# Decoder layer on one core: W_qkv loaded in three parts, first norms on VectorE, mask products and a Gram product moved

## The chip, the cores and the metric

The kernel runs on one core of a Trainium2 chip. The metric is the device time of one execution in microseconds. The engines of the core are TensorE (PE in the profile), VectorE (DVE), ScalarE (ACT), GpSimd (POOL) and SyncE (SP), which here only issues DMAs. They run their own instruction lists in order and meet at semaphores.

## The reference

A decoder layer of three residual blocks over x of 16 x 128 tokens x 256 features, in float32. What matters here is the first block and one product of the second:

```
x = x + attn(layernorm(x), W_qkv, b_qkv, W_out, b_out)      # 16 heads of 16, causal windows of 64
x = x + xattn(layernorm(x), ctx, Wh, ...)                   # scores = (x Wh)(ctx Wh)^T, so Wh Wh^T appears
x = x + ffn(layernorm(x), W_up, W_down, W_gate, W_expert)

qkv = x @ W_qkv + b_qkv                                     # W_qkv is 256 x 768: Q, K, V of 256 columns each
scores = where(causal, q k^T, -inf) * 0.25;  attn = softmax(scores) @ v
```

## The kernel before

The 16 sequences are worked in 8 chunks of 2 (TPC = 2), 256 tokens a chunk. A matrix product is made of three: high part by high part, high by low and low by high, each operand being split into a rounded copy (`_hi`, made by ScalarE or GpSimd) and the rest (`_lo`, made by a subtraction).

**A chunk's first block.** VectorE takes the norm's statistics (`norm1_stats`: bn_stats L775, bn_aggr L778). GpSimd makes ve and rs = (var + eps)^-0.5 (L294, L296) and in `norm1(c)` the normalized rows hn (L304). TensorE turns hn (`turn`, L1155), ScalarE copies the result out as hT_hi (`hT_out`, L461), VectorE makes hT_lo (`hT_split`, L790). TensorE makes K, then Q (`features`, L1169, 12 matmuls each) and V (`tokens`, L1183, 12). Scores go into four banks u_bank in which the mask already lies; VectorE takes row maxima and differences (`soften`, L801 and L803), ScalarE the exponentials (L484); TensorE turns the probabilities (L1217) and multiplies by the values (L1232); VectorE divides (L821, L823).

**Order.** All orders are written out by hand, with semaphores. Before the loop, chunk 0 is brought up to its scores' operands and chunk 1 up to its turned rows. Then pass i (`attention(i)`, i from 0 to 6) does the scores of chunk i, features of chunk i + 1 and the turn of chunk i + 2. After the loop come chunk 7, the second block's rest and the third block.

**Start.** SP issues, in order: x chunk 0, the whole W_qkv, x chunk 1, the mask, the first two weight matrices ("wag"), x chunks 2 to 7. ScalarE issues first_sb (identity and biases) and const_sb (biases, decay, Wh and its transpose). TensorE runs 26 products of zeros (`stay_awake(WAKE)`, L1296), then waits for hn. ScalarE and VectorE split W_qkv by columns in the order K, Q, V, each behind one semaphore ld_wqkv (L542, L878). TensorE makes K, Q, V of chunk 0, then the mask product (L1192) once into c_bank (copied by ScalarE as mask_full, to be laid again later) and once into each u_bank, then turns chunk 1. GpSimd between the two norms fills constants and, once const_sb is there, bv_two; later it splits the wag weights (L333, L335) and adds the output bias to x (L311).

**Gram product.** Wh^T Wh per head (4 matmuls, L1332) goes into g_bank[0] in pass 0, behind the turn of chunk 2; ScalarE copies it as gram_sb. In pass 1 the K features wait for that copy, because they write the same bank.

Of the kernel before, what the change touches and what calls it, by code (L numbers as in the profile page):

```python
# [5 lines left out]
ALU = mybir.AluOpType  # L6
ACT = mybir.ActivationFunctionType
# [5 lines left out]
P = 128  # L13
# [8 lines left out]
def bass_decoder_layer_kernel(nc, x, ctx_in, first_in, w_qkv, const_in, weights_in, mask_in, out):  # L22
# [18 lines left out]
    with ExitStack() as ctx:  # L41
# [54 lines left out]
        rs1, rs2 = (sb(f"rs{n}", [P, TPC]) for n in (1, 2))  # L96
        ve1, ve2 = (sb(f"ve{n}", [P, TPC]) for n in (1, 2))
# [60 lines left out]
        def part_of(packed, first, width):  # L158
# [17 lines left out]
        ld_x0, ld_x1, ld_x, ld_ctx_all, ld_first, ld_wqkv, ld_mask, ld_const, ld_wag, ld_w = map(  # L176
            sem, "ld_x0 ld_x1 ld_x ld_ctx_all ld_first ld_wqkv ld_mask ld_const ld_wag ld_w".split())
# [19 lines left out]
        ag1, pe1, ps1, hn_sb, xb_sb = map(sem, "ag1 pe1 ps1 hn_sb xb_sb".split())  # L197
# [36 lines left out]
        WAKE = 26  # L234
# [4 lines left out]
        def _(sp):  # L239
            sp.dma_start(tiles(x_all[:, 0, :]), x_dram[:, 0]).then_inc(ld_x0, 16)  # L240
            sp.dma_start(wqkv_raw[:, :, :], w_qkv.rearrange("(k p) n -> p k n", p=P)).then_inc(ld_wqkv, 16)
            sp.dma_start(tiles(x_all[:, 1, :]), x_dram[:, 1]).then_inc(ld_x1, 16)
            sp.dma_start(mask_sb[:, :], mask_in).then_inc(ld_mask, 16)
            sp.dma_start(w_raw[:, 0:2 * W2], weights_in[:, 0:2 * W2]).then_inc(ld_wag, 16)
            sp.dma_start(x_all[:, 2:NC, :].rearrange("p c (t d) -> p c t d", t=TPC), x_dram[:, 2:NC]).then_inc(ld_x, 16)
# [38 lines left out]
        def _(pool):  # L284
# [13 lines left out]
            def norm1(c):  # L298
                rsqrt(c, mv1, ve1, rs1, ag1, pe1, ps1, ln_eps)
                pool.wait_ge(ps1, c + 1)  # L300
                if c > 0:
                    pool.wait_ge(hT_ps, c)
                for t in range(TPC):
                    pool.tensor_scalar(hn[:, t, :], x_all[:, c, t * D:(t + 1) * D], mv1[:, t, 0:1], rs1[:, t:t + 1],  # L304
                                       ALU.subtract, ALU.mult).then_inc(hn_sb, 1)
# [150 lines left out]
        def _(act):  # L456
            act.dma_start(first_sb[:, :], first_in).then_inc(ld_first, 16)
            act.dma_start(const_sb[:, :], const_in).then_inc(ld_const, 16)
# [38 lines left out]
            def attention(i):  # L497
                exps(i, 0)
                k_out(i + 1, g_bank[0])
                exps(i, 1)  # L500
                probsT_out(i, 0)
                exps(i, 2)
                q_out(i + 1, g_bank[0])
                probsT_out(i, 1)
                exps(i, 3)
                probsT_out(i, 2)
                probsT_out(i, 3)
                if i + 2 < NC:
                    hT_out(i + 2, u_bank[0])
                if i == 0:  # L510
                    act.wait_ge(gram_ps, 1)
                    act.activation(gram_sb[:, :, :], halves(g_bank[0], KT * P), ACT.Copy).then_inc(gram_sb_done, 1)
# [27 lines left out]
            act.wait_ge(ld_wqkv, 16)  # L540
            for m in (1, 0, 2):
                act.activation(wqkv[0][:, :, m * D:(m + 1) * D], wqkv_raw[:, :, m * D:(m + 1) * D],  # L542
                               ACT.Copy).then_inc(wqkv_hi, 1)
                if m == 0:
                    hT_out(0, g_bank[0])
# [5 lines left out]
            act.wait_ge(mask_ps, 1)  # L551
            act.activation(mask_full[:, :], c_bank[:, :], ACT.Copy).then_inc(mask_full_sb, 1)
            act.wait_ge(mask_full_sb, 1)
# [218 lines left out]
        def _(dve):  # L772
# [71 lines left out]
            def attention(i):  # L844
                for j in range(3):
                    soften(i, j)
                if i == 0:
                    dve.wait_ge(ld_x, 16)
# [13 lines left out]
                for t in range(TPC):  # L862
                    dve.wait_ge(pv_ps, TPC * i + t + 1)
                    att_out(i, t, O_BANKS[t])
                if i + 3 < NC:
                    norm1_stats(i + 3)
                dve.wait_ge(attT_hi, i + 1)
                lo_of(o_bank, attT, attT_lo)

            norm1_stats(0)  # L870
# [3 lines left out]
            dve.wait_ge(ld_wqkv, 16)  # L874
            for n, m in enumerate((1, 0, 2)):
                dve.wait_ge(wqkv_hi, n + 1)
                at = slice(m * D, (m + 1) * D)
                dve.tensor_tensor(wqkv[1][:, :, at], wqkv_raw[:, :, at], wqkv[0][:, :, at].bitcast(F32),  # L878
                                  ALU.subtract).then_inc(wqkv_lo, 1)
# [270 lines left out]
        def _(pe):  # L1150
# [142 lines left out]
            def stay_awake(products):  # L1293

                for _ in range(products):
                    pe.matmul(c_bank[:, 0:KT * P], zeros[:, 0:P], zeros[:, 0:KT * P], start=True, stop=True,  # L1296
                              skip_group_check=True)

            def attention(i):
# [6 lines left out]
                elif i == 1:  # L1306
                    pe.wait_ge(gram_sb_done, 1)
                features(g_bank[0], wqkv, D, hT, k_ps, (hT_lo, i + 2))
                if i > 0:
# [285 lines left out]
```

## Time and profile before

| | us |
|---|---|
| median of 3 runs | 215.48 (215.34 to 216.08) |
| the profiled execution | 214.92 |
| its span, first to last instruction | 213.1 |
| mean granted TensorE clock | 0.982 |
| PE busy | 200.3 (94%) |
| DVE busy | 159.6 (75%) |
| ACT busy | 134.8 (63%) |
| POOL busy | 97.9 (46%) |

The profiled execution is one of several and lies 0.56 us below the median. Matmuls overlap, so the duration of one is longer than its share of a row. The granted clock is a share of 2.4 GHz; 0.50 is 1.2 GHz.

### The profile page before, as it was taken

The page shows a single profiled execution, that of the slowest core. Times are in us where ns is not written, and L with a number is a line of the kernel's source. Part 1 is how long each engine was busy: PE and PEld are TensorE (multiplying, and loading weights), DVE is VectorE, ACT ScalarE, POOL GpSimd, SP SyncE. Part 2 cuts the span into 40 slices and gives each one's busy share as a digit, 9 for nine tenths or more (in the row PEclk, how much of TensorE's full clock was granted, in tenths as well). Part 3 has the DMA queues.
Part 4 walks back from the last instruction along what each step waited for, and adds up shares of the span by engine and source line. Part 5 has one row for each costly group of instructions (what it writes and reads, how often), then busy time and mean ns, then how long its engine had stood idle before and what let it go on. Part 6 is the DMA issues. An engine that isn't in the chain of part 4 may idle for free.

```text
span 213.1 us, 5988 instructions
## 1 busy us (share of the span) xinstructions
PE 200.3 (94%) x2417; PEld 190.3 (89%) x2417; DVE 159.6 (75%) x403; ACT 134.8 (63%) x268; POOL 97.9 (46%) x172
## 2 busy tenths in 40 slices
PE   7299879899999999999999999999999999999992
PEld 6197768799999999999998999999989999999992
DVE  1255939967868799799697697463699899998664
ACT  2343874775784866957958684243898877575530
POOL 1959686609319129069001001104579475764420
PEclk9769999999999999999999999999999999999999
DMA  6961859211120221121112200000000011020112
GB/s 208 383 195 29 249 144 321 57 24 41 38 50 19 44 59 23 35 55 39 38 39 44 42 15 3 3 0 0 0 3 2 0 52 49 0 86 18 51 52 98
DMA packets 13645, 13.89 MB, mean 65 GB/s; under 512 B 1841, under 2 KB 11953, under 8 KB 13489
## 3 DMA queue, kind: packets, MB, share of 16 engines
q1 hardware_dynamic: 13328, 12.78, 20.8%
q10 hardware_dynamic: 288, 0.73, 1.0%
q8 instruction: 19, 0.31, 0.7%
q14 instruction: 10, 0.07, 0.1%
HBM read 7.34 MB, written 2.10 MB: 44 GB/s over the span
## 4 chain that ended last, share of the span: by engine, by line
PE 83%; DVE 7%; POOL 3%; ACT 2%; DMA 2%; issue 1%; DVEq 1%; POOLq 0%; ACTq 0%
PE g_bank L1183 16%; PE g_bank L1169 12%; PE u_bank L1169 8%; PE u_bank L1155 6%; PE u_bank L1217 5%; PE c_bank L1183 4%; PE c_bank L1265 4%; PE g_bank L1232 4%; PE o_bank L1232 4%; PE u_bank L1208 3%; PE u_bank L1183 3%; PE g_bank L1252 2%; POOL hn L304 2%; DVE rowmax L801 2%; PE o_bank L1183 2%; DVE probs L803 2%
## 5 line engine op out<-in xcount | busy, mean ns | idle before, releaser
L294 POOL TENSOR_TENSOR ve<-mv,ln_eps 128x2 f32<-128x2 f32 x16 | 3.1, 195 | 74.0 <-DVE mv L778 73.8
L484 ACT ACTIVATE probs<-probs 128x512 f32<-128x512 f32 x32 | 20.2, 631 | 17.5 <-DVE probs L803 17.0
L803 DVE TENSOR_TENSOR probs<-u_bank,rowmax 128x512 f32<-128x512 f32 x32 | 22.1, 692 | 1.1
L801 DVE TENSOR_REDUCE rowmax<-u_bank 128x8 f32<-128x512 f32 x32 | 21.7, 677 | 1.2 <-PE u_bank L1208 0.9
L492 ACT ACTIVATE probsT<-u_bank 128x512 f32<-128x512 f32 x32 | 18.5, 595 | 4.7 <-PE u_bank L1217 4.7
L1217 PE MATMUL u_bank<-first_sb,probs 128*128 128x128 f32 x128 | 18.7, 275 | 2.0 <-ACT probs L484 2.0
L304 POOL TENSOR_SCALAR hn<-x_all,mv,rs 128x256 f32<-128x256 f32 x16 | 19.5, 1224 | 0.8
L1217 PEld LDWEIGHTS u_bank<-first_sb,probs 128*128 128x128 f32 x128 | 14.4, 141 | 3.0 <-ACT probs L484 2.7
L488 ACT ACTIVATE u_bank<-mask_full 128x512 f32<-128x512 f32 x28 | 15.2, 615 | 0.0
L775 DVE BATCH_NORM_STATS2 bn<-x_all 128x6 f32<-128x256 f32 x32 | 12.0, 416 | 4.3 <-DMA x_all<-in_x_dram 4.0
L382 POOL TENSOR_TENSOR x_all<-x_all,wqkv_raw 128x512 f32<-128x512 f32 x7 | 9.4, 1337 | 11.5 <-DVE x_all L932 6.7
L1169 PE MATMUL g_bank<-hT_hi,wqkv_hi 128*128 128x256 f32 x64 | 12.4, 319 | 0.8 <-ACT hT_hi L461 0.8
L296 POOL TENSOR_TENSOR rs<-ve,minus_half 128x2 f32<-128x2 f32 x16 | 11.2, 703 | 1.3
L790 DVE TENSOR_TENSOR hT_lo<-u_bank,hT_hi 128x512 fp32r<-128x512 f32 x7 | 4.8, 692 | 9.3 <-ACT hT_hi L461 9.3
L311 POOL TENSOR_TENSOR x_all<-x_all,const_sb 128x256 f32<-128x256 f32 x16 | 11.4, 737 | 0.5
L1169 PEld LDWEIGHTS g_bank<-hT_hi,wqkv_hi 128*128 128x128 f32 x64 | 9.4, 206 | 1.8 <-issue 1.5
L1169 PE MATMUL g_bank<-hT_hi,wqkv_lo 128*128 128x256 f32 x64 | 10.6, 290 | 0.0
L1169 PE MATMUL g_bank<-hT_lo,wqkv_hi 128*128 128x256 f32 x64 | 10.6, 289 | 0.0
L1208 PE MATMUL u_bank<-k_two,qT 32*64 32x128 f32 x512 | 9.7, 278 | 0.0
L470 ACT ACTIVATE kT<-g_bank,first_sb 128x256 f32<-128x256 f32 x16 | 6.7, 468 | 4.3 <-PE g_bank L1169 4.3
L1169 PEld LDWEIGHTS g_bank<-hT_hi,wqkv_lo 128*128 128x128 f32 x64 | 9.3, 200 | 0.0
L1169 PEld LDWEIGHTS g_bank<-hT_lo,wqkv_hi 128*128 128x128 f32 x64 | 9.1, 197 | 0.0
(280 smaller groups left out, 609.5 us busy)
## 6 DMA issues: line engine op xcount, KB each, us to landing
v_pairs<-v_tok SPq DMA_DIRECT2D x32, 68.0 KB, 2.5
v_all<-in_ctx_dram SPq DMA_DIRECT2D x1, 2048.0 KB, 10.5
k_two<-kT SPq DMA_DIRECT2D x56, 32.0 KB, 2.0
out_dram<-x_all SPq DMA_DIRECT2D x7, 256.0 KB, 2.1
x_all<-in_x_dram SPq DMA_DIRECT2D x1, 1536.0 KB, 11.2
w_raw<-in_weights_dram SPq DMA_DIRECT2D x1, 1032.0 KB, 6.0
wqkv_raw<-in_w_qkv_dram SPq DMA_DIRECT2D x1, 768.0 KB, 6.8
const_sb<-in_const_dram ACTq DMA_DIRECT2D x1, 642.0 KB, 5.7
```

Source lines behind the costliest of these rows:

```text
L304: pool.tensor_scalar(hn[:, t, :], x_all[:, c, t * D:(t + 1) * D], mv1[:, t, 0:1], rs1[:, t:t + 1], ALU.subtract, ALU.mult).then_inc(hn_sb, 1)
L484: act.activation(p[:, :, :, :], p[:, :, :, :], ACT.Exp, scale=ATT_SCALE).then_inc(exp_sb, 1)
L488: act.activation(u_bank[j][:, :], mask_full[:, :], ACT.Copy).then_inc(mask_laid, 1)
L492: act.activation(probsT[j][:, :], u_bank[j][:, :], ACT.Copy).then_inc(pT_sb, 1)
L801: dve.tensor_reduce(rowmax[:, j, :], bank, AX_X, ALU.max).then_inc(max_sb, 1)
L803: dve.tensor_tensor(probs[j][:, :, :, :].rearrange("p u h k -> p (u h) k"), bank, rowmax[:, j, :].unsqueeze(2).broadcast_to([P, TPC * KT * ...
L1155: last = pe.matmul(bank[:, k * TOK + t * P:k * TOK + t * P + P], src[:, t, k * P:(k + 1) * P], ident, start=(k == t == 0), stop=True, is_t ...
L1169: last = pe.matmul(bank[:, f * TOK:(f + 1) * TOK], w[wn][:, k, col + f * P:col + (f + 1) * P], srcT[sn][:, k, :], start=(f == wn == sn == ...
L1183: last = pe.matmul(bank[:, at:at + width], srcT[sn][:, k, t * P:(t + 1) * P], w[wn][:, k, col:col + width], start=(at == sn == wn == k == ...
L1208: last = pe.matmul(u_bank[j][WINDOW * w:WINDOW * (w + 1), (t * KT + k) * P:(t * KT + k + 1) * P], qT[rows, k, at:at + WINDOW], k_two[rows, ...
L1217: last = pe.matmul(u_bank[j][:, u * P:(u + 1) * P], probs[j][:, u, :, :].rearrange("p h k -> p (h k)"), ident, start=(u == 0), stop=True, ...
L1232: last = pe.matmul(bank[WINDOW * w:WINDOW * (w + 1), pair * 2 * VW:(pair + 1) * 2 * VW], probsT[j][:, at:at + WINDOW], v_pairs[:, t, w, :, ...
```

## The change

W_qkv is loaded in three DMAs, by columns, K's first, with a semaphore for each, and each part is split as it lands. const_sb goes from ScalarE's queue to SP's, behind x chunk 1; the mask goes from SP's queue to ScalarE's; x chunk 2 gets a load of its own. hn of chunks 0 and 1 is made by VectorE. For the other chunks GpSimd makes minus the mean (neg1) and then adds and multiplies where it subtracted and multiplied. The five mask products stand ahead of the first turn on TensorE, 21 zero products stand before them in place of 26, and 5 follow the turn, in o_bank. GpSimd's two memsets of v_tok and v_pairs stand ahead of its part of norm 0. The Gram product goes into c_bank, behind the K features of pass 0.

```diff
         @block.sync
             sp.dma_start(tiles(x_all[:, 0, :]), x_dram[:, 0]).then_inc(ld_x0, 16)
-            sp.dma_start(wqkv_raw[:, :, :], w_qkv.rearrange("(k p) n -> p k n", p=P)).then_inc(ld_wqkv, 16)
+            w_dram = w_qkv.rearrange("(k p) n -> p k n", p=P)
+            for m, landed in ((1, ld_wk), (0, ld_wq), (2, ld_wv)):
+                at = slice(m * D, (m + 1) * D)
+                sp.dma_start(wqkv_raw[:, :, at], w_dram[:, :, at]).then_inc(landed, 16)
             sp.dma_start(tiles(x_all[:, 1, :]), x_dram[:, 1]).then_inc(ld_x1, 16)
-            sp.dma_start(mask_sb[:, :], mask_in).then_inc(ld_mask, 16)
+            sp.dma_start(const_sb[:, :], const_in).then_inc(ld_const, 16)
+            sp.dma_start(tiles(x_all[:, 2, :]), x_dram[:, 2]).then_inc(ld_x2, 16)
             sp.dma_start(w_raw[:, 0:2 * W2], weights_in[:, 0:2 * W2]).then_inc(ld_wag, 16)
-            sp.dma_start(x_all[:, 2:NC, :].rearrange("p c (t d) -> p c t d", t=TPC), x_dram[:, 2:NC]).then_inc(ld_x, 16)
+            sp.dma_start(x_all[:, 3:NC, :].rearrange("p c (t d) -> p c t d", t=TPC), x_dram[:, 3:NC]).then_inc(ld_x, 16)
...
             def norm1(c):                                   # GpSimd
                 rsqrt(c, mv1, ve1, rs1, ag1, pe1, ps1, ln_eps)
+                if c < 2:
+                    return
+                pool.tensor_tensor(neg1[:, :], mv1[:, :, 0], minus_one[:, :], ALU.mult).then_inc(nm1, 1)
                 pool.wait_ge(ps1, c + 1)
-                if c > 0:
-                    pool.wait_ge(hT_ps, c)
+                pool.wait_ge(nm1, c - 1)
+                pool.wait_ge(hT_ps, c)
                 for t in range(TPC):
-                    pool.tensor_scalar(hn[:, t, :], x_all[:, c, t * D:(t + 1) * D], mv1[:, t, 0:1], rs1[:, t:t + 1],
-                                       ALU.subtract, ALU.mult).then_inc(hn_sb, 1)
+                    pool.tensor_scalar(hn[:, t, :], x_all[:, c, t * D:(t + 1) * D], neg1[:, t:t + 1], rs1[:, t:t + 1],
+                                       ALU.add, ALU.mult).then_inc(hn_sb, 1)
...
-            norm1(0)
             pool.memset(v_tok[:, :, :, :, DH:VW], 1.0).then_inc(pool_const, 1)
             pool.memset(v_pairs[:, :, :, :, :, :], 0.0).then_inc(pool_const, 1)
+            norm1(0)
+            norm1(1)
             pool.wait_ge(ld_const, 16)
             for t in range(TPC):
                 pool.tensor_copy(bv_two[:, t * D:(t + 1) * D], bv_sb).then_inc(bv_twice, 1)
-            norm1(1)
...
             act.dma_start(first_sb[:, :], first_in).then_inc(ld_first, 16)      # ScalarE
-            act.dma_start(const_sb[:, :], const_in).then_inc(ld_const, 16)
+            act.dma_start(mask_sb[:, :], mask_in).then_inc(ld_mask, 16)
...
-            for m in (1, 0, 2):
-                act.activation(wqkv[0][:, :, m * D:(m + 1) * D], ...).then_inc(wqkv_hi, 1)
-                if m == 0:
-                    hT_out(0, g_bank[0])
+            wqkv_part(1, ld_wk)
+            wqkv_part(0, ld_wq)
+            act.wait_ge(mask_ps, 1)
+            act.activation(mask_full[:, :], c_bank[:, :], ACT.Copy).then_inc(mask_full_sb, 1)
+            act.wait_ge(mask_full_sb, 1)
+            hT_out(0, g_bank[0])
+            wqkv_part(2, ld_wv)
...
             norm1_stats(0)                                  # VectorE
...
-            dve.wait_ge(ld_wqkv, 16)
-            for n, m in enumerate((1, 0, 2)):
-                dve.wait_ge(wqkv_hi, n + 1)
-                ...
-                if m == 0:
-                    hT_split(0, g_bank[0])
+            wqkv_part(0, 1, ld_wk)
+            norm1(0)
             dve.wait_ge(ld_x1, 16)
             norm1_stats(1)
+            hT_split(0, g_bank[0])
+            wqkv_part(1, 0, ld_wq)
+            wqkv_part(2, 2, ld_wv)
+            dve.wait_ge(hT_ps, 1)
+            norm1(1)
...
             stay_awake(WAKE)                                # TensorE; WAKE = 21, was 26
+            pe.wait_ge(ld_mask, 16)
+            mask_product(c_bank).then_inc(mask_ps, 1)
+            for j in range(NU):
+                mask_product(u_bank[j])
             pe.wait_ge(ld_first, 16)
             pe.wait_ge(hn_sb, TPC)
             turn(g_bank[0], hn, hT_ps)
+            stay_awake(FILL, o_bank)                        # FILL = 5
             pe.wait_ge(wqkv_hi, 1)
...
             tokens(both(o_bank), hT, wqkv, D, 2 * D, v_ps)
-            pe.wait_ge(ld_mask, 16)
-            mask_product(c_bank).then_inc(mask_ps, 1)
-            for j in range(NU):
-                mask_product(u_bank[j])
...
                 features(g_bank[0], wqkv, D, hT, k_ps, (hT_lo, i + 2))          # in attention(i)
+                if i == 0:
+                    pe.wait_ge(ld_const, 16)
+                    pe.wait_ge(mask_full_sb, 1)
+                    for h in range(KT):
+                        mm = pe.matmul(c_bank[:, h * P:(h + 1) * P], whT_sb[:, h, :], whT_sb[:, h, :],
+                                       start=True, stop=True)
+                    mm.then_inc(gram_ps, 1)
...
                     turn(u_bank[0], hn, hT_ps)
-                if i == 0:
-                    pe.wait_ge(ld_const, 16)
-                    pe.wait_ge(q_sb, 2)
-                    for h in range(KT):
-                        mm = pe.matmul(g_bank[0][:, h * P:(h + 1) * P], whT_sb[:, h, :], whT_sb[:, h, :],
-                                       start=True, stop=True)
-                    mm.then_inc(gram_ps, 1)
-                else:
+                if i > 0:
```

## Rows read from the trace of the kernel before

**Rows 1.** The chain that ended last: start us, us, what.
```profile
0.72 3.26 DMA x_all<-in_x_dram
...
5.51 0.72 POOL rs L296
...
6.32 2.44 POOL hn L304 x2
...
8.90 1.10 PE g_bank L1155 x4
...
10.77 4.71 PE g_bank L1169 x24
15.47 1.40 PE o_bank L1183 x12
16.87 0.23 PE c_bank L1192
17.11 0.86 PE u_bank L1192 x4
17.97 0.45 PE g_bank L1155 x4
...
25.94 2.44 POOL hn L304 x2
...
28.43 0.66 PE u_bank L1155 x4
29.09 0.45 PE g_bank L1332 x4
...
50.70 1.43 PE g_bank L1169 x12
```

**Rows 2.** The page: shares of the whole chain by engine.
```profile
PE 83%; DVE 7%; POOL 3%; ACT 2%; DMA 2%; issue 1%; DVEq 1%; POOLq 0%; ACTq 0%
```

**Rows 3.** Windows: stretch, length, busy time by engine, clock, DMA share, GB/s.
```profile
5.60:7.60 2.00, 0.00 (x0) 0.00 (x0) 0.00 (x0) 0.00 (x0) 1.90 (x3) 1.00 1.02 391
7.60:8.90 1.30, 0.00 (x1) 0.03 (x1) 0.08 (x1) 0.82 (x2) 1.30 (x3) 0.50 1.09 388
...
14.40:14.60 0.20, 0.20 (x3) 0.20 (x3) 0.00 (x0) 0.17 (x2) 0.20 (x1) 0.91 0.00 0
...
27.40:28.40 1.00, 0.05 (x1) 0.00 (x0) 0.00 (x0) 0.60 (x1) 0.98 (x1) 1.00 0.19 40
```

**Rows 4.** The timeline: start us, us, instruction, and idle time before it.
```profile
1.09 4.51 PE L1296 MATMUL c_bank<-zeros 128*128 128x256 bf16 x26 [1.09 <-POOL zeros L285]
...
8.08 1.15 ACT L542 ACTIVATE wqkv_hi<-wqkv_raw 128x512 fp32r<-128x512 f32 x2 [4.93 <-DMA wqkv_raw<-in_w_qkv_dram]
8.82 1.29 DVE L878 TENSOR_TENSOR wqkv_lo<-wqkv_raw,wqkv_hi 128x512 fp32r<-128x512 f32 x2 [3.69 <-ACT wqkv_hi L542]
...
16.52 0.61 POOL L333 CAST wag_hi<-w_raw 128x512 fp32r<-128x512 f32 x1
...
21.86 0.66 PE L1217 MATMUL u_bank<-first_sb,probs 128*128 128x128 f32 x4 [0.70 <-ACT probs L484]
...
30.64 0.26 DVE L821 RECIPROCAL rsum<-o_bank 128x16 f32<-128x16 f32 x1 [0.19 <-PE o_bank L1232]
...
41.38 0.73 DVE L783 TENSOR_SCALAR x1n<-x_all,mv,rs 128x256 f32<-128x256 f32 x2
...
99.90 1.41 DVE L783 TENSOR_SCALAR x1n<-x_all,mv,rs 128x256 f32<-128x256 f32 x2
...
100.25 0.91 POOL L319 TENSOR_TENSOR later_lo<-w_raw,later_hi 128x344 fp32r<-128x344 f32 x1
```

**Rows 5.** DMA issues: what, queue, count, size, us to landing.
```profile
wqkv_raw<-in_w_qkv_dram SPq DMA_DIRECT2D x1, 768.0 KB, 6.8
const_sb<-in_const_dram ACTq DMA_DIRECT2D x1, 642.0 KB, 5.7
```

**Rows 6.** One group on GpSimd: busy us, mean ns, idle before.
```profile
L294 POOL TENSOR_TENSOR ve<-mv,ln_eps 128x2 f32<-128x2 f32 x16 | 3.1, 195 | 74.0 <-DVE mv L778 73.8
```

More of the change, by code:

```diff
@@ L96, in bass_decoder_layer_kernel @@
         rs1, rs2 = (sb(f"rs{n}", [P, TPC]) for n in (1, 2))
+        neg1 = sb("neg1", [P, TPC])
         ve1, ve2 = (sb(f"ve{n}", [P, TPC]) for n in (1, 2))
@@ L173, in bass_decoder_layer_kernel @@
         c_bank = pb("c_bank")
-        ld_x0, ld_x1, ld_x, ld_ctx_all, ld_first, ld_wqkv, ld_mask, ld_const, ld_wag, ld_w = map(
-            sem, "ld_x0 ld_x1 ld_x ld_ctx_all ld_first ld_wqkv ld_mask ld_const ld_wag ld_w".split())
+        ld_x0, ld_x1, ld_x2, ld_x, ld_ctx_all, ld_first, ld_wk, ld_wq, ld_wv, ld_mask, ld_const, ld_wag, ld_w = map(
+            sem, "ld_x0 ld_x1 ld_x2 ld_x ld_ctx_all ld_first ld_wk ld_wq ld_wv ld_mask ld_const ld_wag ld_w".split())
         zeros_set, small_set, pool_const, first_keys, parity_set, bv_twice = map(
@@ L195, in bass_decoder_layer_kernel @@
         kh_dma, vh_dma = map(sem, "kh_dma vh_dma".split())
-        ag1, pe1, ps1, hn_sb, xb_sb = map(sem, "ag1 pe1 ps1 hn_sb xb_sb".split())
+        ag1, pe1, ps1, nm1, hn_sb, xb_sb = map(sem, "ag1 pe1 ps1 nm1 hn_sb xb_sb".split())
         ag2, pe2, ps2, x1n_sb = map(sem, "ag2 pe2 ps2 x1n_sb".split())
@@ L233, in bass_decoder_layer_kernel @@
         O_BANKS = (o_bank, g_bank[1])
-        WAKE = 26
+        WAKE = 21
+        FILL = 5
         block = ctx.enter_context(nc.Block())
@@ L511, in attention @@
                     act.wait_ge(gram_ps, 1)
-                    act.activation(gram_sb[:, :, :], halves(g_bank[0], KT * P), ACT.Copy).then_inc(gram_sb_done, 1)
+                    act.activation(gram_sb[:, :, :], halves(c_bank, KT * P), ACT.Copy).then_inc(gram_sb_done, 1)
                 else:
@@ L538, in _, with wqkv_part @@
             act.activation(exp_warm[:, :], zeros[:, 0:1], ACT.Exp)
-            act.wait_ge(ld_first, 16)
-            act.wait_ge(ld_wqkv, 16)
-            for m in (1, 0, 2):
-                act.activation(wqkv[0][:, :, m * D:(m + 1) * D], wqkv_raw[:, :, m * D:(m + 1) * D],
-                               ACT.Copy).then_inc(wqkv_hi, 1)
-                if m == 0:
-                    hT_out(0, g_bank[0])
+            def wqkv_part(m, landed):
+                at = slice(m * D, (m + 1) * D)
+                act.wait_ge(landed, 16)
+                act.activation(wqkv[0][:, :, at], wqkv_raw[:, :, at], ACT.Copy).then_inc(wqkv_hi, 1)
+            wqkv_part(1, ld_wk)
[5 more added lines that the diff above has]
+            wqkv_part(2, ld_wv)
+            act.wait_ge(ld_first, 16)
             k_out(0, g_bank[1])
@@ L550, in _ @@
             q_out(0, g_bank[0])
-            act.wait_ge(mask_ps, 1)
-            act.activation(mask_full[:, :], c_bank[:, :], ACT.Copy).then_inc(mask_full_sb, 1)
-            act.wait_ge(mask_full_sb, 1)
             hT_out(1, g_bank[1])
@@ L847, in attention @@
                 if i == 0:
-                    dve.wait_ge(ld_x, 16)
+                    dve.wait_ge(ld_x2, 16)
                     norm1_stats(2)
@@ L864, in attention @@
                     att_out(i, t, O_BANKS[t])
+                if i == 0:
+                    dve.wait_ge(ld_x, 16)
                 if i + 3 < NC:
@@ L868, in attention, with norm1, wqkv_part @@
                 lo_of(o_bank, attT, attT_lo)
+            def norm1(c):
+                normalize(c, x_tile(c), hn, mv1, rs1, ps1, hn_sb)
+            def wqkv_part(n, m, landed):
+                at = slice(m * D, (m + 1) * D)
+                dve.wait_ge(landed, 16)
+                dve.wait_ge(wqkv_hi, n + 1)
+                dve.tensor_tensor(wqkv[1][:, :, at], wqkv_raw[:, :, at], wqkv[0][:, :, at].bitcast(F32),
+                                  ALU.subtract).then_inc(wqkv_lo, 1)
             norm1_stats(0)
@@ L873, in _ @@
                               ALU.add).then_inc(parity_set, 1)
-            dve.wait_ge(ld_wqkv, 16)
-            for n, m in enumerate((1, 0, 2)):
-                dve.wait_ge(wqkv_hi, n + 1)
-                at = slice(m * D, (m + 1) * D)
-                dve.tensor_tensor(wqkv[1][:, :, at], wqkv_raw[:, :, at], wqkv[0][:, :, at].bitcast(F32),
-                                  ALU.subtract).then_inc(wqkv_lo, 1)
-                if m == 0:
-                    hT_split(0, g_bank[0])
+            wqkv_part(0, 1, ld_wk)
+            norm1(0)
             dve.wait_ge(ld_x1, 16)
             norm1_stats(1)
+            hT_split(0, g_bank[0])
[3 more added lines that the diff above has]
+            norm1(1)
             dve.wait_ge(ld_first, 16)
@@ L1291, in cross_out, with stay_awake @@
                 mm.then_inc(o_ps, 1)
-            def stay_awake(products):
+            def stay_awake(products, bank=c_bank):
                 for _ in range(products):
-                    pe.matmul(c_bank[:, 0:KT * P], zeros[:, 0:P], zeros[:, 0:KT * P], start=True, stop=True,
+                    pe.matmul(bank[:, 0:KT * P], zeros[:, 0:P], zeros[:, 0:KT * P], start=True, stop=True,
                               skip_group_check=True)
@@ L1305, in attention @@
                     pe.wait_ge(w_sb, i - 1)
-                elif i == 1:
-                    pe.wait_ge(gram_sb_done, 1)
                 features(g_bank[0], wqkv, D, hT, k_ps, (hT_lo, i + 2))
+                if i == 0:
+                    pe.wait_ge(ld_const, 16)
[4 more added lines that the diff above has]
+                    mm.then_inc(gram_ps, 1)
                 if i > 0:
```

## The prediction

> **What bounds the kernel now.** I read the chain that ended last first [rows 1]. From 42 us on it is nearly all TensorE, in blocks of twelve matmuls at 1.42 to 1.43 us, and TensorE has 83% of the whole chain [rows 1, 2]. Nothing in the diff shortens that part, but an earlier start would be carried through it. The beginning of the chain, up to 31 us, is another matter: there it runs through one engine after the other, so the change is priced along it. The reader should see five stretches in [rows 1]: the norm of chunk 0 on GpSimd (2.44 us), its turn on TensorE (1.10), K's and Q's features (24 matmuls, 4.71), V (1.40), five mask products (0.23 + 0.86), then the turn of chunk 1 (ends at 18.42). Next I read the granted clock in windows [rows 3]. TensorE stops at 5.60 and idles 3.30 us for hn [rows 4]. The clock is 1.00 up to 7.60, 0.50 (1.2 of 2.4 GHz) from there, and comes back only at about 14.44. So 4.71 us for 24 matmuls is a price of the lower level: the same twelve take 1.43 us at the higher one. Last I read the timeline [rows 4] and the DMA issues [rows 5] for what each engine waits on: ScalarE and VectorE stand until W_qkv lands whole, at about 8.05.
>
> **Part 1: loads.** In one ring the loads come in order of issue. x's first chunk lands at 3.98, W_qkv (768 KB) at 1.22 + 6.8 = 8.0; in those 4.05 us nearly all of the 642 KB of constants came in as well, on the other queue [rows 1, 5]. That is 1,410 KB in 4.05 us, 0.35 KB per ns. After the change the constants stand behind x's second chunk, and only the mask (48 KB) shares. K's columns (256 KB and the mask): 0.87 us, so they land at about 4.85. Q's follow 0.74 us later at 5.6, V's at 6.3, x's chunk 1 at 7.1, constants 8.9, x's chunk 2 at 9.7, the first weights 11.2. Bounds for K's columns: 4.6 (chunk 0 also comes earlier without the constants) and 5.5. The later loads move back but nothing early needs them: chunk 2's statistics come after three softmax rounds (GpSimd's hn of it begins at 25.94 now [rows 1]), and the three more issues on SP have no wait ahead of them. The wag splits on GpSimd begin at 11.2 in place of 16.52 [rows 4], 5.3 us earlier, more than the lead that the rest gets below, so what follows them isn't late.
>
> **Part 2: norm 0 on VectorE.** ScalarE copies K's columns from 4.9 (0.62, then 0.69 for the low part on VectorE [rows 4]), so VectorE is free at 6.25. rs of chunk 0 is there at 5.51 + 0.72 = 6.23; the two memsets now ahead of it lie in GpSimd's idle time before 5.1. Both bounds meet. The same pair of TensorScalar on VectorE as x1n takes 0.73 us [rows 4], so hn is done at about 7.1 in place of 8.76 (and 6.32 + 0.73 is the earliest). Turn at 7.1 + 0.14 = 7.24. It costs 0.66 us from a standing TensorE at full clock (the row at 28.43 [rows 1]) in place of 1.10. From the turn's end to K's features it is 0.77 us now (10.00 to 10.77, ScalarE's hT_hi and two gaps) and stays so: they start at 8.67 in place of 10.77: **-2.1 us** (bounds -1.6, -2.25). The five fills (some 0.1 us each, from below) lie in that 0.77.
>
> **Part 3: clock.** The 26 zero products took 4.51 us, 173 ns in the mean [rows 4], so without five they end at 4.7 to 5.1. The mask products then run to about 6.3, if the mask has landed. TensorE idles 6.3 to 7.24, turns to 7.90, fills to about 8.4, and idles 0.2. The clock fell 2.0 us into an idle stretch of 3.30, and it stayed at 1.00 through one of about 1.0 [rows 3]; so I take it as staying up. K and Q then take 1.69 (from standing: 0.26 more than a row of 1.43) + 1.43 = 3.1 in place of 4.71: **-1.6 us** (bounds -1.6 and 0). Are the operands there? VectorE takes chunk 1's statistics from 7.1 (1.1 as for chunk 0, whose data landed at 3.98 and whose rs began at 5.51, behind ve's 0.20 and some gaps), so to 8.2; hT_lo 8.55 to 9.24, needed at 9.6; Q's low part to 9.93, needed at 10.36; V's to 10.6, needed at 11.8. All in time, by 0.4 us and more. That 0.4 is the cover; beyond it lateness counts in full.
>
> **Part 4: masks ahead of the first turn.** They leave the stretch between V and chunk 1's turn: 0.23 + 0.86 = **-1.1 us**, and cost nothing in their new place, where TensorE stood for hn. mask_full (0.6) moves into ScalarE's wait for the turn, 6.2 to 6.8. TensorE waits in order for the mask, so the turn and all behind it depend on that load.
>
> **Part 5: norm 1 on VectorE.** rs of chunk 1 at 9.3, VectorE free at 10.6, hn at 11.35, needed when V ends at 13.2. k_two (0.5) follows at once, needed at 13.65. GpSimd splits weights from 11.2 on. Here a row warns: at 99.90 two such TensorScalar took 1.41 us, not 0.73, with a GpSimd TensorTensor beginning at 100.25 [rows 4]. The cover of 1.8 us takes one such loss of 0.7 for each pair. The Trainium skill (SBUF — State Buffer, "Who interferes with whom") says that VectorE's copies and TensorScalar can need the port pair shared with GpSimd, and that the later one waits for the whole instruction; by that rule a loss here is as long as one GpSimd instruction, 0.91 for the one in the row, still inside the cover. The row at 99.90 agrees in kind.
>
> At the end of chunk 1's turn the sum is -2.1 - 1.6 - 1.1 = **-4.8 us**: 13.6 in place of 18.42.
>
> **Part 6: Gram product.** In pass 0 it moves from behind chunk 2's turn, where its 0.45 us are on the chain [rows 1], to behind K's features, where TensorE idles 0.70 for the first exponentials [rows 4]: no cost there, 0.25 left over. Its removal helps only up to VectorE: rsum waited 0.19 for the first values product [rows 4], and at the second VectorE, which comes from its own work, may gain some of the rest: **-0.35**, between -0.19 and -0.45. With the constants at 8.9 and mask_full long read, its two new waits are free. Pass 1 no longer waits for the copy.
>
> **Part 7: norms 2 to 7 on GpSimd.** One negation more, 0.2 us by ve, which has the same shape [rows 6], with its gap **+0.25**. In pass 0 it is on the chain (GpSimd 25.94 [rows 1]); later GpSimd has slack (ve waits 74 us in 16 times [rows 6]). ADD and MULT in place of SUBTRACT and MULT: no row shows that form on GpSimd. It is the same kind of instruction with as many operands as the one that took 1.22 us here (2.44 for two [rows 1]), so I take no change. The other bound is a cast of twice the size, 0.61 us [rows 4], so about 0.3 a tile: 0.9 less for each.
>
> **Sum.** -4.8 - 0.35 + 0.25 = -4.9 us. The profiled execution took 214.92 us (span 213.1, 1.8 around it), so 210.0; on the median of the runs, 215.48, which is 0.56 above it, **210.5 us**. What I leave out is that TensorE's later chain may also lose or win a few tenths in its pauses.
>
> **The rivals.**
> A. The clock falls all the same. The stretch 6.3 to 8.67 holds only a turn of 0.66 and fills of 0.5, so it is 2.4 us poor in work, and the old drop came after 2.0. Then the turn's 0.4 may stay won, but the features cost up to 4.71 again: -3.3, so 212.2. Against it: from 27.4 to 28.4 TensorE did nearly nothing, with a turn behind that and one ahead, and the clock stayed at 1.00 [rows 1, 3]. The Trainium skill (TensorE: Matmul & The Clock Gate, "Part 4: PE-mode transpose") says that a transpose does not count as work for the clock. By that the first turn would be no help here and this rival gains weight; the row at 27.4 leans the other way. Chance 0.13.
> B. Loads queued together share the bandwidth, so K's columns land with V's at about 6.3. hn then comes at 6.35 + 0.62 + 0.69 + 0.73 = 8.4, 1.3 later than in my sum: 211.8, and TensorE idles 2.1 us, with A's loss behind it at worst. Against it: chunk 0 landed at 3.98 with 768 KB queued behind it. Chance 0.08.
> C. The new GpSimd form is faster. Then chunk 2's turn comes up to 1.0 us earlier (TensorE's idle before 28.43 is 0.99) and the kernel stands at 209.5. For it only the odd 1.22 us for 256 columns beside 0.91 for a two-tensor subtraction of 344 [rows 1, 4]. Chance 0.15.
> D. The other side, slower: the mask lands late, and TensorE waits in order ahead of the first turn. The sum breaks even once that turn starts 4.9 us after 7.24, at 12.1, that is with the mask landing at 10.8. If the ScalarE queue were served only after SP's (whose last load, 1280 KB behind 11.2, lands at 14.5 to 15), the turn would start at 15.8, the result be 8.5 us worse than my sum: 219. Against it: the constants on that queue landed in 5.7 us beside SP's loads [rows 5]. Chance 0.03.
> E. An earlier start is not carried (a DMA or GpSimd ends passes 0 and 1 at a fixed time, such as the bias adds behind a wag load at 11.2): within 0.3%, about 215.3. Chance 0.02.
>
> **How the numbers follow.** The forecast holds 0.59, with a range of its own of 209.8 to 211.3. The bounds of parts 2, 6 and 7 make that. The full range goes down to C (209.2) and up past A and B (212.5) and leaves D, E and the worst of B out. Below 0.3% (0.65 us) a measurement can't tell this kernel from no change. Faster: forecast, A, B, C, 0.95; same: E, 0.02; slower: D, 0.03.
>
> **What would show it.** K's columns copied at about 4.9; hn by VectorE ending near 7.1; clock 1.00 throughout from 5 to 14 us; K's features from about 8.7, in 3.1 for 24; chunk 1's turn ending at about 13.6; the Gram product inside an idle stretch near 16.3; no row of masks at 13 us. Wrong if the 0.50 level stands in any window after 5 us, if TensorE waits on mask_sb, if VectorE's pair at 10.6 takes over 2.5 us, or if the lead of 4.8 us at 13.6 has shrunk by 42.

## The result: 208.5 us, 3.3% faster, outside the range

Four runs of the changed kernel took 208.43 to 208.59 us, median 208.5, beside 215.5 (215.34 to 216.08) before: a ratio of 0.967 (0.965 to 0.969). I had forecast 210.5, with a range of 209.2 to 212.5. The direction was right and the size was not: -7.0 us where I had -4.9. The profiled execution took 208.48 us, 6.44 less than that of before, with a span of 206.7 us. The 7.0 lies at the upper end: with 47 more executions of before, measured beside the experiments below, its median is 215.0 us, and the gain 6.5.

The chain that ended last, of the kernel after, up to pass 1 (start us, us, what; compare [rows 1]):
```profile
5.05 0.64 ACT wqkv_hi L551
...
5.79 0.69 DVE wqkv_lo L891
6.48 0.66 DVE hn L795 x2
...
7.28 0.64 PE g_bank L1178 x4
...
8.00 0.61 ACT hT_hi L470
...
8.74 3.09 PE g_bank L1192 x24
11.84 1.40 PE o_bank L1206 x12
13.24 0.45 PE g_bank L1178 x4
...
22.00 0.67 PE u_bank L1240 x4
...
22.69 0.60 ACT probsT L501
...
23.34 1.13 PE o_bank L1255 x32
```
Up to 13.69 it is the forecast within 0.15 us: K's columns copied from 5.05 (I had 4.9), hn at 7.14 (7.1), K's features at 8.74 (8.67), 3.09 us for K and Q (3.1), chunk 1's turn ended at 13.69 (13.6). The lead there is 18.42 - 13.69 = 4.73 us. In the second half of the fence two rows of [rows 1] are missing: GpSimd's hn of chunk 2 and the Gram product. The chain now runs over the probabilities' turn and ScalarE's copy.

The timeline of the kernel after, same columns as [rows 4]:
```profile
9.24 1.48 DVE L891 TENSOR_TENSOR wqkv_lo<-wqkv_raw,wqkv_hi 128x512 fp32r<-128x512 f32 x2
...
9.58 1.40 POOL L337 COPY bv_two<-const_sb 128x256 f32<-128x256 f32 x2
...
10.65 0.81 DVE L795 TENSOR_SCALAR hn<-x_all,mv,rs 128x256 f32<-128x256 f32 x2
11.18 0.75 POOL L342 CAST wag_hi<-w_raw 128x512 fp32r<-128x512 f32 x1 [0.20 <-DMA w_raw<-in_weights_dram]
...
16.27 0.60 PE L1334 MATMUL c_bank<-const_sb 128*128 128x128 f32 x4
...
21.01 0.19 POOL L308 TENSOR_TENSOR neg<-mv,minus_one 128x2 f32<-128x2 f32 x1
...
21.38 1.09 POOL L313 TENSOR_SCALAR hn<-x_all,neg,rs 128x256 f32<-128x256 f32 x2 [0.18 <-issue]
...
22.53 0.66 PE L1178 MATMUL u_bank<-first_sb,hn 128*128 128x128 f32 x4
```
The row to look at is 21.38: two rows of hn in ADD and MULT take GpSimd 1.09 us, where SUBTRACT and MULT took 2.44 [rows 1]. It ends at 22.47, while TensorE is still turning the last probabilities (22.00 to 22.67), so GpSimd is off the chain. The last probabilities' turns of passes 0 and 1 and the first values in the timeline of the kernel before:
```profile
26.79 0.66 PE L1217 MATMUL u_bank<-first_sb,probs 128*128 128x128 f32 x4 [0.23 <-ACT probs L484]
...
29.46 1.13 PE L1232 MATMUL o_bank<-v_pairs,probsT 128*64 128x34 f32 x32
...
42.17 0.66 PE L1217 MATMUL u_bank<-first_sb,probs 128*128 128x128 f32 x4 [1.05 <-ACT probs L484]
```
Where the lead was made, from like rows of both traces:

| stretch ending with | before | after | lead |
|---|---|---|---|
| K's features begin | 10.77 | 8.74 | 2.03 |
| chunk 1's turn ends | 18.42 | 13.69 | 4.73 |
| last probabilities' turn of pass 0 begins | 26.79 | 22.00 | 4.79 |
| chunk 2's turn begins | 28.43 | 22.53 | 5.90 |
| values of pass 0 begin | 29.46 | 23.34 | 6.12 |
| last probabilities' turn of pass 1 begins | 42.17 | 35.72 | 6.45 |
| span | 213.1 | 206.7 | 6.4 |

So the early lead was carried to the end, as forecast, and 1.3 us more were won between 22.00 and 23.34. Another 0.33 came in pass 1. In the kernel before VectorE stands for 0.22 us ahead of the last row maxima of that pass, waiting for nothing that the profile shows; in the kernel after it goes straight on, so its next subtraction starts 6.46 us earlier than before where the statistics ahead of it started 6.12 earlier:
```profile
40.04 0.69 DVE L801 TENSOR_REDUCE rowmax<-u_bank 128x8 f32<-128x512 f32 x1 [0.22 <-issue]
```
```profile
33.61 0.66 DVE L813 TENSOR_REDUCE rowmax<-u_bank 128x8 f32<-128x512 f32 x1
```
That pause stands at this place in all six traces of the kernel before and its variants, and in none of the twelve of the kernel after and its variants.

### The profile page after: what moved, and what is told of

Same layout as the page of the kernel before. It is cut to its first block, busy times and chain, and to the rows that moved or that the text cites. A ratio compares the mean times of both kernels' runs of the same rounds, so it can differ in the third digit from the quotient of the medians.

```text
span 206.7 us, 5997 instructions
## 1 busy us (share of the span) xinstructions
PE 198.4 (96%) x2417; PEld 188.4 (91%) x2417; DVE 161.3 (78%) x407; ACT 134.7 (65%) x268; POOL 86.5 (42%) x174
## 4 chain that ended last, share of the span: by engine, by line
PE 84%; DVE 8%; ACT 3%; DMA 2%; issue 1%; DVEq 1%; SPq 0%; ACTq 0%
PE g_bank L1206 16%; PE g_bank L1192 11%; PE u_bank L1192 8%; PE u_bank L1178 6%; PE u_bank L1240 6%; PE c_bank L1206 4%; PE c_bank L1288 4%; PE o_bank L1255 4%; PE g_bank L1255 4%; PE u_bank L1231 3%; PE u_bank L1206 3%; PE g_bank L1275 2%; DVE probs L815 2%; DVE rowmax L813 2%; PE o_bank L1206 2%; DMA wqkv_raw<-in_w_qkv_dram 2%
## 5 line engine op out<-in xcount | busy, mean ns | idle before, releaser
L1192 PE MATMUL g_bank<-hT_hi,wqkv_hi 128*128 128x256 f32 x64 | 11.5, 301 | 0.4 <-ACT hT_hi L470 0.3
L1192 PE MATMUL g_bank<-hT_hi,wqkv_lo 128*128 128x256 f32 x64 | 10.1, 280 | 0.0
L1192 PEld LDWEIGHTS g_bank<-hT_hi,wqkv_hi 128*128 128x128 f32 x64 | 8.6, 189 | 1.2 <-issue 0.9
L1231 PEld LDWEIGHTS u_bank<-k_two,qT 32*64 32x64 f32 x512 | 7.7, 130 | 1.3 <-issue 1.0
L1255 PE MATMUL g_bank<-v_pairs,probsT 128*64 128x34 f32 x256 | 8.8, 224 | 0.0
L802 DVE TENSOR_TENSOR attT_lo<-o_bank,attT_hi 128x512 fp32r<-128x512 f32 x7 | 4.8, 692 | 5.1 <-ACT attT_hi L470 5.1
```

The lines of the kernel that those rows point to most:

```text
L1192: last = pe.matmul(bank[:, f * TOK:(f + 1) * TOK], w[wn][:, k, col + f * P:col + (f + 1) * P], srcT[sn][:, k, :], start=(f == wn == sn == ...
L1231: last = pe.matmul(u_bank[j][WINDOW * w:WINDOW * (w + 1), (t * KT + k) * P:(t * KT + k + 1) * P], qT[rows, k, at:at + WINDOW], k_two[rows, ...
L1255: last = pe.matmul(bank[WINDOW * w:WINDOW * (w + 1), pair * 2 * VW:(pair + 1) * 2 * VW], probsT[j][:, at:at + WINDOW], v_pairs[:, t, w, :, ...
```

## Experiments on the missing 1.3 us

**GpSimd's form.** The changed kernel with the old form back in chunks 2 to 7; `sub_form` leaves the negation out, `sub_with_neg` keeps it.
```diff
-                    pool.tensor_scalar(hn[:, t, :], x, neg1[:, t:t + 1], rs1[:, t:t + 1], ALU.add, ALU.mult)
+                    pool.tensor_scalar(hn[:, t, :], x, mv1[:, t, 0:1], rs1[:, t:t + 1], ALU.subtract, ALU.mult)
```


> The changed kernel with GpSimd's norms of chunks 2 to 7 in the old form (SUBTRACT and MULT, no negation). Theory G (the ADD/MULT form is what the sum missed): two hn rows cost 2.44 us again in place of 1.09, chunk 2's turn comes 1.35 - 0.36 (negation and its gap) = 1.0 us later, TensorE idles for it, and the time is 208.5 + 1.0 to 1.3 = 209.5 to 209.8 us. Rival (the missing time is in the later passes, not in this form): 208.5, within 0.2.

> As sub_form, but the negation is still computed and waited for. Theory G: the negation costs 0.36 us on the chain of pass 0 once GpSimd is its bound, so 209.9 to 210.1 us: my forecast of 210.5 within 0.5. Rival (GpSimd was never the bound of pass 0): 208.5.

Measured: 209.29 us (209.28 to 209.34) and 209.61 (209.50 to 211.67); the kernel after repeated on another chip gave 208.54, so +0.75 and +1.07. The chain of `sub_form`:
```profile
20.33 0.71 POOL rs L302
21.04 0.09 issue
21.13 2.44 POOL hn L311 x2
23.57 0.04 issue
23.62 0.66 PE u_bank L1176 x4
24.27 1.06 PE o_bank L1253 x32
```
GpSimd's 2.44 us are back on the chain, and the values begin at 24.27, 0.93 later than with the new form. In `sub_with_neg` the hn rows start at 21.33, 0.20 later: the price of the negation once GpSimd is the bound. Its two lowest runs are 0.2 above `sub_form` too; the profiled one (209.70) also holds a pause of TensorE of 0.83 us in pass 1, of a kind taken up below. Theory G holds; its sizes were a quarter to a third of a microsecond too large. `sub_with_neg` is the kernel as I had priced it. The first values in the chain of the kernel before, and in its chain:
```profile
29.53 1.06 PE o_bank L1232 x32
```
```profile
24.47 1.06 PE o_bank L1255 x32
```
They end at 30.59 and 25.53, a lead of 5.06 us, where my sum had 4.9; with the new form they end at 24.47 (23.34 + 1.13), a lead of 6.12.

The edit swaps two things at once: the operations, and the tile that the first scalar is read from (mv1, made by VectorE, or neg1, made by GpSimd). No run has one without the other. So what is shown is the price of the two forms as they stand in the code; that it is ADD against SUBTRACT, and not the operand, is not shown.

The kernel before with nothing but the new form and its negation, in all eight norms:

> The kernel before with the ADD/MULT form and its negation on GpSimd in all eight norms. Theory G: hn of chunk 0 ends 1.35 - 0.3 = 1.0 us sooner and is on the chain, chunk 2's is again 1.0 sooner: 215.5 - 2.0 = 213.5, somewhat more if the clock's fall is shortened. Rival (the form is fast only beside the other edits): 215.5 within 0.3.

213.0 us (212.04 to 213.62) beside 215.07 for the kernel before on that chip: -2.1. The form is fast without the other edits. In its profile K's features start at 9.63 in place of 10.77, and what ends last before them is W_qkv's one load (7.80) with its two splits, not hn.

**Gram product back behind chunk 2's turn.**

> The changed kernel with the Gram product back behind chunk 2's turn in pass 0. By the prediction's term +0.35 (208.85 us). By the changed kernel's timeline less: the values product waits for ScalarE's copy until 23.34, the turn with the Gram product would end at about 23.5, so +0.15 (208.65 us). Told apart by whether the chain of pass 0 holds the Gram product.

208.71 us (208.69 to 208.83), +0.17. The values begin at 23.62 and the Gram product is on the chain again for 0.45 us, but most of that lies beside ScalarE's copy. My term was 0.35.

## Experiments on the terms that were right

**Masks.** The products return to their place between V and chunk 1's turn, with WAKE = 31.

> The changed kernel with its five mask products back between V and the turn of chunk 1, and ten more products of zeros at the start in their old slot, so that TensorE idles no longer than before. By the sum of the prediction (0.23 + 0.86 on the chain): 208.5 + 1.1 = 209.6 us. Rival (VectorE, not TensorE, sets the start of chunk 1's softmax): under 0.5 more, 208.5 to 209.0.

209.61 us (209.54 to 209.66): +1.07, and in the profile 0.23 + 0.86 stand between 13.20 and 14.29. TensorE's time counts in full there, as the sum had it.

**One load.** W_qkv whole, one semaphore.

> The changed kernel with W_qkv in one load. It lands about 1.5 to 2 us after K's part does (6.6 to 7.1 in place of 5.0), hn of chunk 0 waits behind the low part on VectorE, so the features start 1.6 to 2.1 us later; TensorE then idles about 2.6 us ahead of the first turn and the clock may fall. 208.5 + 1.6 to 2.1 = 210.1 to 210.6 us with the clock kept, up to 2 us more with it lost. Rival (norms on GpSimd and TensorE set the start, not the loads): 208.5.

209.72 us (209.70 to 209.74), +1.2. The chain of `one_load`:
```profile
1.22 5.06 DMA wqkv_raw<-in_w_qkv_dram
...
8.06 0.33 DVE hn L793
...
8.53 0.64 PE g_bank L1176 x4
...
10.00 3.08 PE g_bank L1190 x24
```
It landed at 6.28, sooner than the 6.6 to 7.1 expected for this run and just where the rate of Part 1 has V's columns (6.3). The features came 1.26 later. TensorE idled 1.7 us (6.8 to 8.53), and 24 matmuls still took 3.08: the clock was kept.

**Norm 0 on GpSimd, in the new form.**

> The changed kernel with the norm of chunk 0 on GpSimd, in the new ADD/MULT form (chunk 1's stays on VectorE). rs at 6.28, negation 0.36 with its wait, two rows 1.09: hn at 7.75 in place of 7.14, so 208.5 + 0.6 = 209.1 us. Rival (with the old form's price, 2.44, as my forecast had it): 210.0 or more. If VectorE's freed 0.66 us matters, less than 209.1.

209.56 us (209.49 to 209.62), +1.0. hn ended at 7.87, chunk 1's turn at 14.42, 0.73 late. The other 0.3 comes late in the kernel: the turn of pass 4 (81.49) still starts 0.73 us behind that of the kernel after, the turn of pass 5 (95.84) 1.10 behind, with a pause of VectorE of 0.45 us at 92.64 between them that the kernel after does not have. Its cause is open. So even at the new form's price, moving this norm to VectorE pays, but far less than the old 2.44 us suggest.

**The clock.** `little_wake` has 4 products of zeros at the start and none behind the turn.

> The changed kernel with 4 products of zeros at the start in place of 21 and none behind the first turn. Theory (the clock must be brought up by work before the features): the first turn and K's features run at the pace of 1.2 GHz, some or all of 24 matmuls at 4.71 in place of 3.09 us and the masks slower; 208.5 + 1 to 2 = 209.5 to 210.5 us, with more spread between runs. Rival (the mask products alone raise it): 208.5 to 208.8.

211.12 us, in two pairs (210.62, 210.64; 211.60, 211.64). Its chain, and one window:
```profile
7.27 1.10 PE g_bank L1178 x4
...
9.20 4.70 PE g_bank L1192 x24
```
```profile
12.00:13.00 1.00, 1.00 (x7) 1.00 (x7) 0.20 (x1) 0.80 (x2) 0.92 (x2) 1.00 1.10 349
```
The turn and the features cost what they did at 1.2 GHz in the kernel before, 1.10 and 4.70 [rows 1], 0.46 + 1.61 = 2.1 us more than after, which is the profiled run's 210.6. The window is to be read with care: the clock column says 1.00, and yet only 7 matmuls were under way in that microsecond, where the kernel after has 11 between 12 and 13. In this trace the column reads 1.00 in every window up to 200 us, so it seems to show the level only from the first recorded change on; before that, the pace of like matmuls tells the level. The same caution holds for the kernel after, whose first change also comes behind 200 us: that its clock was up at the start is shown by 24 matmuls in 3.09 us. The other pair of runs took one us more; why is open.

The other way round, the kernel before with zeros until hn is there, first 54 products:

> The kernel before with 54 products of zeros in place of 26, which fill TensorE's wait for hn (28 more at about 0.107 us: to 8.6 us). Theory (4.71 us for 24 matmuls is a price of the clock alone): granted clock 1.00 from the start, turn 1.10 to 0.5, K and Q 4.71 to 3.1, so 215.5 - 2.1 = 213.4 us. Rival (the operands from VectorE, wqkv_lo for Q at 11.9, bound the features as well): the lead is under 1.5 us, 214 or more.

216.04 us (215.49 to 217.09) beside 215.07: not faster, slower. In the profiled run the clock was 0.999 and K's features took 1.67 for twelve, and the zeros had run too far, to 9.7 us. (Eight of the ten runs have a mean clock of 0.988 to 0.990, so it fell somewhere in them; no trace shows where.) But the lead of 1 us at the first softmax was gone in pass 1:
```profile
31.75 1.04 PE u_bank L1208 x51
32.78 2.38 issue
35.16 0.52 PE u_bank L1208 x12
```
TensorE stood for 2.38 us in the middle of the 64 small matmuls of one stage, waiting for nothing that the profile shows. DMAs in 32 to 33 us of that trace (queue: packets, MB, share of 16 engines):
```profile
q1 hardware_dynamic: 175, 0.36, 99.9%
q8 instruction: 1, 0.02, 6.0%
```
One packet of the instruction queue, on engines that the 2 MB load of ctx keeps full. By itself this is no proof: the trace of the kernel before has such a packet too, between 33 and 34 us at a share of 101% for the loads, and TensorE doesn't stand there. Two experiments on this:

> The kernel before with 42 products of zeros in place of 26, so that they end ahead of hn (the 54 of before_awake ran to 9.7 us, past it). Clock kept. Theory (once the features run at the higher clock, GpSimd's norm of chunk 1, done at 16.6 whatever the clock, sets chunk 1's turn): the lead at that turn is 17.97 - 16.7 = 1.25 us and no more, so 214.0 to 214.3 beside 215.3. Rival (the clock's terms of 0.4 and 1.6 us are worth their 2.0 by themselves): 213.3.

> before_awake (54 products of zeros) with the load of ctx in two: chunks 0 and 1 (512 KB) where the whole was, the other six behind the keys of chunk 2, with a wait on TensorE in pass 4. Theory (the 2.38 us for which TensorE stood in the middle of the scores of pass 1 in before_awake is an instruction fetch behind ctx's packets): the standstill is gone and the time falls by 1.5 to 2.4 us from 216.04, to 213.6 to 214.5. Rival (the standstill comes from the program's place in memory or anything but the ctx load): 216, within 0.4.

```diff
-            sp.dma_start(v_all[:, :, :, :], ctx[:, :]).then_inc(ld_ctx_all, 16)
+            sp.dma_start(v_all[:, 0:2, :, :], ctx[:, 0:2]).then_inc(ld_ctx_all, 16)
...
                 spread_keys(c)
+                if c == 2:
+                    sp.dma_start(v_all[:, 2:NC, :, :], ctx[:, 2:NC]).then_inc(ld_ctx_rest, 16)
```
With 42 products the four runs took 214.12, 216.07, 218.23 and 218.75 us, beside 214.36, with mean clocks of 1.00, 0.989, 0.975 and 0.974: in three of them the clock was not up throughout, and so the run does not decide between theory and rival. The profiled one (214.12) has its clock up and still stands for 1.69 us at 32.35, behind the scores. With 54 and the load split: 213.36 us (213.25 to 213.86) beside 214.36, and no standstill. So the standstill goes with the undivided ctx load, by one trace and six times of the kernel with it divided; that a late instruction is the mechanism is inferred from one packet and not shown. The divided load also shows that the clock alone was not worth its two terms: in `awake_ctx_split` GpSimd's norm of chunk 1 is next on the chain (2.44 us from 13.64), chunk 1's turn ends at 16.79, a lead of 1.6 us, and the profiled execution takes 1.67 less than that of before. The medians differ by only 1.0, because six of the nine executions of before on that chip belong to the faster group described next. In the change, norm 1 on VectorE removes that bound: hn of chunk 1 is done at 11.46 there.

**Is the standstill part of the time before?** The kernel before with only the ctx load split:

> The kernel before with only ctx's load in two (chunks 0 and 1 in the old place, the rest behind the keys of chunk 2). Theory F (TensorE's instruction fetches behind ctx's packets are part of the time before in some executions, which is why the measured gain of 7.0 us is above the 6.4 of the two profiled ones): the spread above the lowest runs shrinks and the median falls by 0.2 to 0.8 us beside the kernel before. Rival (the spread is the clock's alone): no change within 0.2.

215.02 us (214.24 to 215.47) beside 215.02: theory F fell. The spread goes with the clock. In 47 executions of the kernel before, beside all these experiments (one more, of 328.96 us, is left out), 22 had a mean granted clock of 0.989 to 0.991 and took 214.14 to 214.67 us, 25 had 0.981 to 0.984 and took 214.90 to 216.77. The profiles of before (0.982) and of `before_ctx_split` (0.983) lie in the second group, and the clock did not change at the same moment in them. `before_ctx_split`, chain and windows (compare the 4.71 in [rows 1] and the fall at 7.60 in [rows 3]):
```profile
8.90 1.10 PE g_bank L1158 x4
...
10.77 4.99 PE g_bank L1172 x24
```
```profile
7.00:8.00 1.00, 0.00 (x0) 0.00 (x0) 0.00 (x0) 0.12 (x1) 1.00 (x2) 1.00 1.14 375
8.00:9.00 1.00, 0.10 (x1) 0.13 (x2) 0.38 (x1) 1.00 (x2) 1.00 (x3) 0.61 1.00 390
...
15.00:16.00 1.00, 1.00 (x10) 1.00 (x10) 0.12 (x1) 0.50 (x2) 1.00 (x2) 0.97 0.00 0
```
The fall came after 8.0 and the return after 15.0, 0.6 us later than in the other trace, and the features took 0.28 more, of the 0.32 by which the two executions differ. After the change the clock is 0.996 to 1.000 in every run of it, and three of four repeated runs lie within 0.04 us. The profiled execution of before, 214.92, is at the cheap end of its group and in the middle of all 47. The four executions that the change was measured against (215.34 to 216.08) all lie in the range of the slower group, which is why the gain from their median is the larger one.

## Does more follow from it? VectorE's order

The repeated kernel:

> The changed kernel itself, unchanged, beside the three below on their chip: 208.5 us, within 0.2.

208.54 us (208.51 to 209.35). The highest run is the profiled one, and its chain shows the small cover that the forecast named (0.4 us at hT_lo):
```profile
2.75 5.95 DMA x_all<-in_x_dram
8.69 0.02 issue
8.72 0.43 DVE bn L787
...
9.71 0.67 DVE hT_lo L802
```
x's chunk 1 landed at 8.69 in place of 7.5. Its statistics stand ahead of hT_lo on VectorE, so K's last group waited. Two orders were tried: chunk 2's statistics ahead of chunk 0's V copy (`early_stats`), and besides, Q's low part ahead of chunk 1's statistics (`early_stats_q`).
```diff
             norm1(0)
+            wqkv_part(1, 0, ld_wq)
             dve.wait_ge(ld_x1, 16)
             norm1_stats(1)
             hT_split(0, g_bank[0])
-            wqkv_part(1, 0, ld_wq)
...
+            dve.wait_ge(ld_x2, 16)
+            norm1_stats(2)
             dve.wait_ge(ld_const, 16)
             v_out(0, o_bank)
```


> The changed kernel with the norm statistics of chunk 2 taken ahead of chunk 0's V copy, in VectorE's idle 1.1 us at 12.2, and no longer among the four softmax rounds of pass 0. If VectorE's rounds set the end of pass 0: -1.0 us, 207.5. If TensorE's own work does, which runs from 17.1 to 21.8 with next to no pause: the last turn of probabilities starts at 21.8 in place of 22.0, so -0.2 to -0.3 us, 208.2 to 208.3.

> early_stats with VectorE's low part of Q's columns ahead of chunk 1's statistics, in the wait for x's chunk 1. In a usual execution as early_stats, within 0.1 (hT_lo some 0.3 us later and still in time at 9.6); in one where x's chunk 1 lands late, as in the profile of the repeated changed kernel (8.69 in place of 7.5), it loses less than its 0.8 us, so the highest run comes down.

> early_stats_q with ctx's load in two. No standstill of TensorE showed in the changed kernel's profile, so no change in the median (within 0.15 of early_stats_q); if a fetch is slowed there too, up to 0.5 less.

208.56 us (208.04 to 208.73), 208.12 (208.04 to 208.17) and 208.10 (208.06 to 208.18). The first is undecided, and its profile (208.73) shows why. VectorE's timeline there:
```profile
10.71 1.21 DVE L795 TENSOR_SCALAR hn<-x_all,mv,rs 128x256 f32<-128x256 f32 x2
11.84 1.58 DVE L907 TENSOR_SCALAR k_two<-kT,parity 128x512 f32<-128x512 f32 x1
13.34 0.74 DVE L787 BATCH_NORM_STATS2 bn<-x_all 128x6 f32<-128x256 f32 x2
...
14.38 0.69 DVE L826 TENSOR_TENSOR v_tok<-o_bank,bv_two 128x512 f32<-128x512 f32 x1
```
hn and k_two took 1.21 and 1.58 us beside GpSimd's splits of the wag weights, where the kernel after has 0.81 and 0.76. The GpSimd row beside k_two in the same trace:
```profile
11.85 1.29 POOL L344 TENSOR_TENSOR wag_lo<-w_raw,wag_hi 128x512 fp32r<-128x512 f32 x1
```
This is the collision that Part 5 weighed. The edit stands behind these rows, so it is not what made them longer; with chunk 2's statistics behind it the cover is used up, and V's copy is late. The second and third are the fastest kernels here, 0.4 us under the changed one's median on two other chips, and even the slowest run of either is below the fastest of that. In the second the last probabilities' turn ends at 21.81 and ScalarE's two copies (1.09) are what the values then wait for: TensorE and ScalarE, not VectorE, bound the end of pass 0. Splitting ctx adds nothing where no standstill was.

## Why the prediction was wrong

**The step that failed is Part 7's price of ADD and MULT:** "It is the same kind of instruction with as many operands as the one that took 1.22 us here ... so I take no change." It took 0.55. With that the chain of pass 0 leaves GpSimd: the first values end 6.12 us earlier than before, where `sub_with_neg`, which has the price that I assumed, has 5.06. The reason I gave for the choice, the nearest row, was no evidence about another form; the lower bound, 0.3 a tile, was in the text, and 0.55 lies between. The mechanism stood as rival C with a chance of 0.15, for which I had one hint and gave it too little weight.

**Rival C's own number was wrong too.** I took its gain as TensorE's idle 0.99 us and set it against my forecast, which still held +0.25 for the negation. Off the chain, the negation costs nothing: the same rows give 4.8 + 0.35 + 1.0 = 6.15, and the lead at the values was 6.12. So C was worth 209.3, not 209.5.

**The base.** The profiled execution of before stood 0.56 us below the median of its runs, and I added that difference to the forecast as if it stayed. It goes with the fall of the clock, whose moment differs between executions and which the change takes away: after it, profile and median agree to 0.02 (the repeated kernel's profile is 0.8 above its median for another reason, the late landing of x's chunk 1). But it was also the luck of the draw. Over all 51 executions the median of before is 215.0, 0.1 above the profiled one, so the half microsecond between 6.4 and 7.0 is owed to which four were drawn.

**The sum of the misses.** 7.0 - 4.9 = 2.1 us is made of 1.06 for the form and its negation (6.12 - 5.06), 0.56 for the base, 0.33 in pass 1 and 0.15 of small differences. The 0.33 is of the kind that the prediction left out, "a few tenths in its pauses"; it could as well have gone the other way.

**Point by point.** Part 1: the order of landing was right and the rate nearly so; K's columns landed at 5.03 in place of 4.85, and the whole of W_qkv in `one_load` at 6.28, where my rate had 6.3. Parts 2 and 3: -2.03 and -1.62 measured, -2.1 and -1.6 forecast. Part 4: -1.09 on the chain, +1.07 when undone. Part 5: the pair took 0.81 and GpSimd's copies beside VectorE's subtractions 1.40 in place of about 1.0, inside the cover. In `early_stats` k_two took 1.58 in place of 0.49 beside a GpSimd subtraction of 1.29, which agrees in kind with the rule of the Trainium skill cited there (SBUF — State Buffer, "Who interferes with whom"). Part 6: the place was right; its 0.35 measured 0.17 in the time once GpSimd was off the chain. Part 7's negation, +0.25 on the chain, measured 0.20 in `sub_with_neg` and nothing where GpSimd is off the chain. Rival A: the clock stayed, also through 1.7 us of idling in `one_load`. Rivals B and D: K's columns landed at 5.03 alone, the mask before 5.0. Pass 1: its 0.33 us are VectorE's pause, shown above. GpSimd's form is not its cause, since `before_add_form` has the new form and the pause and `sub_form` the old form and no pause; what is stays open.

## What to carry to other kernels

Where a change swaps one operation of an engine for another and no row shows the new one, keep the whole interval in the forecast and price it by what the chain would do at both ends; if the instruction is on the chain, that is the widest term of the sum. If a wait near the start lets TensorE's clock fall, the time before scatters by when the fall comes, so take its median over many executions, not over four, and say which part of a profile's distance from it the change will remove. And a part undone is worth its term only while nothing else waits at the same place: the clock's 2.0 us were 1.6 alone, the Gram product's 0.35 were 0.17.

## What the runs showed of the hardware

- On GpSimd a TensorScalar of 128 x 256 float32 with two per-partition scalars took 1.22 us in SUBTRACT and MULT with VectorE's mean as the first scalar, and 0.55 in ADD and MULT with the negated mean made by GpSimd. On VectorE the first of the two took 0.43 (mean of four).
- TensorE stood for up to 2.38 us inside a run of matmuls while a 2 MB load filled the DMA engines; with the load in two it did not. It came with 28 or 16 more products of zeros (56 or 32 instructions) at the start of TensorE's list; `sub_with_neg`, which has none more, showed one of 0.83.
- The granted clock column can read 1.00 in a stretch that runs at the pace of 1.2 GHz: in `little_wake` 24 matmuls took 4.70 us under it, 3.09 in the kernel after.
- VectorE stood for 0.22 us at one place in pass 1 in six traces of the kernel before and its variants, and not in twelve of the kernel after and its variants.
